# Routing of seven batches inside attention, and weight parts and a down product moved from the front into the first expert stage

## The edit

The norm, turn and gate products of seven batches instead of four (`EARLY`) are done inside attention's block; they are spread over its last two batches and its tail, and the copy of a turned batch is a step of its own. In the front one batch is left to normalise, turn and gate. The ranking's steps are placed between the gatings of the shared expert, low parts 8 to 11 and the last down product with its add are issued in the expert stage, the token list and the slot list are separate steps, and GpSimd waits before its first gather for the tokens and for the end of the listing products, in the first layer for the slots too; in the second layer the slots are waited for before the first scatter. The shared expert's buffers are allocated beside the weights, and its down products alternate between two PSUM banks.

```diff
+    early_bank = lambda c: m.banks[:, (1, 1, 0, 7, 4, 5, 6)[c], :]
...
                     w.early_norm(p)
+                    if p == 1:
+                        w.early_turn(0)
+                    if p == 2:
+                        w.early_copy(0)
+                    if p == 3:
+                        w.early_turn(1)
+                if b == B - 1:
+                    if p == 0:
+                        w.early_norm(4)
+                        w.early_copy(1)
+                        w.early_turn(2)
+                    if p == 1:
+                        w.early_copy(2)
+                        w.early_gates(0)
+                        w.early_gates(1)
+                    if p == 2:
+                        w.early_gates(2)
+                    if p == 3:
+                        w.early_norm(5)
         last = NQ * B - 1
+        w.stats(B - 2)
+        w.early_norm(6)
         w.take_out(last)
-        w.early_turn(0)
+        w.early_turn(3)
+        w.early_copy(3)
         w.rows(last)
-        w.early_turn(1)
+        w.early_turn(4)
+        w.early_copy(4)
         w.collect(last)
+        w.early_gates(3)
         w.turn_y(B - 1)
         w.copy_y(B - 1)
-        w.early_turn(2)
+        w.early_turn(5)
+        w.early_copy(5)
+        w.early_gates(4)
         w.project(B - 1)
-        w.early_turn(3)
-        for c in range(EARLY):
-            w.early_gates(c)
-        w.stats(B - 2)
+        w.early_turn(6)
+        w.early_copy(6)
+        w.early_gates(5)
+        w.early_gates(6)
         for s in range(S):
             w.add(B - 1, s)
...
                 pe.wait_ge(v_ready, min(b + 3, B))
+                if b == B - 2:
...
             def early_turn(self, c):
                 if c == 0:
+                    pe.wait_ge(ms_ready, B)
+                elif c == 1:
+                    pe.wait_ge(early_turned, 1)
+                elif c == 2:
+                    pe.wait_ge(x1_done, B - 2)
+                elif c == 3:
                     pe.wait_ge(exp_done, 2 * NQ * B)
                 pe.wait_ge(early_normed, c + 1)
                 for kb in range(KB):
                     for s in range(S):
-                        last = pe.transpose(m.banks[:, 4 + c, (kb * S + s) * P:(kb * S + s + 1) * P],
+                        last = pe.transpose(early_bank(c)[:, (kb * S + s) * P:(kb * S + s + 1) * P],
                                             k.xn[:, S * c + s, kb * P:(kb + 1) * P], m.ident[:])
                 last.then_inc(early_in, 1)
 
             def early_gates(self, c):
                 if c == 0:
                     pe.wait_ge(first_here, 16 * (3 + KB + len(k.weights[1][1])))
-                    pe.wait_ge(ms_ready, B)
-                pe.wait_ge(early_turned, c + 1)
+                pe.wait_ge(early_turned, max(c + 1, 2))
                 gate_products(pe, m, k, c)
 
         first = PE(None)
...
 
-            def early_turn(self, c):
+            def early_copy(self, c):
                 act.wait_ge(early_in, c + 1)
-                act.activation(k.xt[:, c].rearrange("p k t -> p (k t)"), m.banks[:, 4 + c, :], ACT.Copy).then_inc(early_turned, 1)
+                act.activation(k.turned(c).rearrange("p k t -> p (k t)"), early_bank(c), ACT.Copy).then_inc(early_turned, 1)
...
 
-EARLY = 4
+EARLY = 7
...
 
-    def rows(self):
+    def tokens(self):
         t, dve, then, k = self.t, self.dve, self.then, self.k
         dve.wait_ge(t.named, 1)
         then(dve.tensor_scalar(k.token_of[:], t.named_psum, float(TOK), None, ALU.add))
+        k.tokens_known = (t.step, self.done)
+
+    def slots(self):
+        t, dve, then, k = self.t, self.dve, self.then, self.k
         then(dve.scalar_tensor_tensor(out=t.unused[:], in0=t.named_psum, scalar=0.0, in1=t.neg_spare[:],
                                       op0=ALU.is_equal, op1=ALU.mult))
         dve.wait_ge(t.planed, 1)
         then(dve.scalar_tensor_tensor(out=t.unused[:], in0=t.plane_psum, scalar=float(TOK), in1=t.unused[:],
                                       op0=ALU.mult, op1=ALU.subtract))
-        then(dve.scalar_tensor_tensor(out=k.slot_of[:], in0=t.unused[:], scalar=2.0 * TOK, in1=t.named_psum,
-                                      op0=ALU.add, op1=ALU.add))
-        k.rows_known = (t.step, self.done)
+        dve.scalar_tensor_tensor(out=k.slot_of[:], in0=t.unused[:], scalar=2.0 * TOK, in1=t.named_psum,
+                                 op0=ALU.add, op1=ALU.add).then_inc(t.slotted, 1)
 
     def weigh(self):
...
     sem = lambda name: nc.alloc_semaphore(f"{v.tag}r_{name}")
-    th, s1, h = (sb(n, [P, 2, HSB * S * P]) for n in ("th", "s1", "h"))
-    result = m.banks[:, 7, :]
+    result = lambda c: m.banks[:, 7 if c % 2 else 0, :]
 
     @block.sync
...
             pe.wait_ge(h_done, c + 1)
-            at_least(pe, added, c)
-            shared_down(pe, k, result, h[:, c % 2]).then_inc(down_done, 1)
+            at_least(pe, added, c - 1)
+            if c == 4:
+                pe.wait_ge(*k.slots_known)
+            shared_down(pe, k, result(c), h[:, c % 2]).then_inc(down_done, 1)
 
         up(0)
-        turn(4)
-        turn(5)
-        gates(4)
+        turn(7)
         up(1)
+        gates(7)
         down(0)
-        gates(5)
-        turn(6)
-        gates(6)
-        turn(7)
         up(2)
-        gates(7)
+        pe.wait_ge(added, 1)
+        rank.count(pe)
         down(1)
-        for c in range(2, FRONT - 1):
-            up(c + 1)
-            if c == 2:
-                rank.count(pe)
-            elif c == FRONT - 2:
-                rank.list(pe)
-            down(c)
-        down(FRONT - 1)
+        up(3)
+        down(2)
+        up(4)
+        pe.wait_ge(added, 3)
+        rank.list(pe)
+        up(5)
+        down(3)
+        down(4)
+        pe.wait_ge(h_done, FRONT)
+        k.last_down = lambda pe: down(LAST)
 
     @block.scalar
...
         act.preload_act_table(ACT.Exp)
-        for n in range(3):
+        for n in range(4):
             take_high(n)
         tanh(0)
-        take_x(4)
-        take_x(5)
-        take_high(3)
+        take_x(7)
         take_high(4)
+        take_high(5)
         tanh(1)
-        take_high(5)
+        rank.lay_out(act)
+        rank.exponentials(act)
+        tanh(2)
         take_high(6)
-        take_x(6)
         take_high(7)
-        take_x(7)
-        take_high(8)
-        take_high(9)
-        tanh(2)
-        rank.lay_out(act)
         tanh(3)
-        rank.exponentials(act)
-        take_high(10)
-        take_high(11)
+        rank.negate(act)
         tanh(4)
-        rank.negate(act)
-        for c in range(5, FRONT):
-            tanh(c)
+        for n in range(8, k.all_parts):
+            take_high(n)
+        tanh(5)
 
     @block.vector
...
+
+        norm(7)
         take_low(dve, 0)
         take_low(dve, 1)
         gated(0)
-        for n in range(2, 5):
-            take_low(dve, n)
-        gated(1)
-        add(0)
-        for n in range(5, 10):
-            take_low(dve, n)
-        gated(2)
+        take_low(dve, 2)
+        take_low(dve, 3)
         dve.wait_ge(logits_in, B - EARLY)
         dve.tensor_copy(k.logits[:], m.banks[:, 1, 0:NT * E].rearrange("p (t e) -> p e t", e=E)).then_inc(logits_ready, 1)
         dve.wait_ge(logits_ready, 1)
@@ -1247,22 +1274,35 @@
         steps.choose(0)
         steps.choose(1)
         steps.pair()
-        add(1)
-        gated(3)
-        add(2)
+        gated(1)
+        add(0)
         steps.place()
         steps.positions()
+        gated(2)
+        add(1)
+        steps.tables()
+        add(2)
+        gated(3)
+        steps.experts()
+        steps.tokens()
         gated(4)
+        steps.slots()
+        take_low(dve, 4)
+        take_low(dve, 5)
+        gated(5)
+        take_low(dve, 6)
+        take_low(dve, 7)
+        steps.weigh()
         add(3)
-        steps.tables()
-        gated(5)
-        steps.experts()
-        steps.rows()
-        take_low(dve, 10)
-        take_low(dve, 11)
         add(4)
-        steps.weigh()
-        add(5)
+
+        def remaining(dve, n):
+            if n == 0:
+                add(LAST)
+            for part in range(k.up_parts + 2 * n, k.up_parts + 2 * n + 2):
+                take_low(dve, part)
+
+        k.remaining = remaining
 
 
...
         w.turn_x(1)
+        w.rest(0)
         w.pick(0)
         w.up(0)
         w.pick(1)
         w.turn_x(2)
+        w.rest(1)
         for t in range(NTL):
             if t + 1 < NTL:
...
 
-        pool.wait_ge(*k.rows_known)
+        pool.wait_ge(*k.tokens_known)
+        pool.wait_ge(*k.tables_read)
+        if r:
+            pool.wait_ge(*k.slots_known)
         if k.stored:
             pool.wait_ge(k.stored, k.all_stored)
         for t in range(GB):
@@ -1433,6 +1479,8 @@
                 gather(t + GB)
             if t >= SCATTER_LAG:
                 done = t - SCATTER_LAG
+                if done == 0 and not r:
+                    pool.wait_ge(*k.slots_known)
```

(36 more changed lines are left out.)

## What the kernel has to compute

```python
x = x + attention(layernorm(x))          # 16 heads, softmax over both axes, then @ W
xt = layernorm(x)                        # 2048 tokens x 256
logits = xt @ gate_w.T                   # the router, 4 experts
probs = softmax(logits); topk_weight, topk_idx = top_k(probs, 2)
y = sum over e of combine[:, e] * (silu(xt @ w1[e].T) * (xt @ w3[e].T)) @ w2[e].T    # hidden 512
y = y + (silu(xt @ sw1.T) * (xt @ sw3.T)) @ sw2.T                                    # shared expert, hidden 256
x = x + y
# second layer: RWKV time mixing on layernorm(x), then a second mixture with 8 experts
```

## Where the time went without the edit

| | |
|---|---|
| median of 3 runs | 732.92 us (732.75 to 733.7) |
| profiled execution, its own time | 731.65 us |
| its span in the trace | 729.7 us |
| TensorE busy | 660.3 us (90% of the span) |
| VectorE busy | 518.9 us (71%) |
| ScalarE busy | 349.0 us (48%) |
| TensorE's mean granted clock | 0.952 |
| turning one batch, 4 matmuls, in the front | 0.60 to 0.63 us |
| adding one batch of the shared expert, VectorE | 0.69 us |
| VectorE idle before the first gating instruction of a tile (35 tiles) | 83.2 us in all |

### Its profile

How to read it: one execution, slowest core, us unless ns; L and a number is a source line. 1 busy time by engine, 2 the same in 40 slices (tenths; PEclk the granted TensorE clock), 3 DMA queues, 4 the chain that set the end, 5 groups by cost and what they waited for, 6 DMA issues and landing times. The chain is left out here.

```text
span 729.7 us, 13761 instructions
## 1 busy us (share of the span) xinstructions
PE 660.3 (90%) x4339; PEld 538.6 (74%) x4339; DVE 518.9 (71%) x1087; ACT 349.0 (48%) x735; POOL 337.1 (46%) x326
## 2 busy tenths in 40 slices
PE   8989999879989999999997999999988679999950
PEld 6656666568868888888886888888877348888840
DVE  5878888957865555544444699998782868888847
ACT  1767777736403333333333565554552844554420
POOL 4977767510053344334224255555331066777530
PEclk9999999998999999999999999999976799999985
DMA  6900000101013111111106940000010022333229
GB/s 197 337 2 3 1 2 15 45 11 53 1 56 105 58 59 51 52 58 55 34 22 206 363 146 2 1 0 1 30 58 30 1 65 76 101 101 102 78 81 311
DMA packets 37185, 54.23 MB, mean 74 GB/s; under 512 B 6644, under 2 KB 28918, under 8 KB 36982
## 3 DMA queue, kind: packets, MB, share of 16 engines
q1 hardware_dynamic: 27832, 31.78, 13.0%
q0 software_dynamic: 7104, 19.41, 8.5%
q10 hardware_dynamic: 2176, 2.10, 0.9%
HBM read 37.28 MB, written 15.99 MB: 73 GB/s over the span
## 5 line engine op out<-in xcount | busy, mean ns | idle before, releaser
L1926 PE MATMUL banks<-r_xt,r_w_mixed 128*128 128x256 f32 x384 | 84.9, 380 | 0.7 <-ACT r_xt L2023 0.7
L1577 DVE SCALAR_TENSOR_TENSOR f0x_s<-f0x_th,banks 128x512 f32<-128x512 f32 x35 | 24.1, 687 | 83.2 <-ACT f0x_th L1536 83.2
L1437 POOL DMA_INDIRECT f_y<-f0x_yout,f_slot_of x35 | 34.5, 984 | 99.6 <-ACT f0x_yout L1552 99.6
L1926 PEld LDWEIGHTS banks<-r_xt,r_w_mixed 128*128 128x128 f32 x384 | 72.1, 189 | 11.0 <-ACT r_xt L2023 1.0
L1536 ACT ACTIVATE f0x_th<-banks 128x512 f32<-128x512 f32 x35 | 21.0, 600 | 86.9 <-PE banks L1488 86.9
L1423 POOL DMA_INDIRECT f0x_xg<-f_xn,f_token_of x35 | 34.9, 996 | 55.7 <-DVE f_slot_of L1046 44.3
L659 DVE TENSOR_REDUCE a_ssum<-a_e 128x6 f32<-128x1536 f32 x32 | 56.0, 1748 | 1.3 <-ACT a_e L526 1.0
L1488 PE MATMUL banks<-f_w_hi,f0x_xt_hi 128*128 x140 | 55.4, 396 | 0.9 <-DVE f0x_xt_lo L1571 0.9
L1488 PE MATMUL banks<-f_w_lo,f0x_xt_hi 128*128 x140 | 55.6, 397 | 0.0
L1423 POOL DMA_INDIRECT f1x_xg<-f_xn,f_token_of x39 | 40.6, 1041 | 32.4 <-DVE f_slot_of L1046 19.3
L1488 PE MATMUL banks<-f_w_hi,f0x_xt_lo 128*128 x140 | 55.2, 394 | 0.0
(11 more groups left out here) (368 smaller groups left out, 1895.9 us busy)
## 6 DMA issues: line engine op xcount, KB each, us to landing
f_w_lo<-in_f_w13T SPq DMA_DIRECT2D x4, 2048.0 KB, 11.1
r_y<-f_y SPq DMA_DIRECT2D x16, 256.0 KB, 4.9
f_w_lo<-in_f_w2T SPq DMA_DIRECT2D x4, 512.0 KB, 15.1
f_xn<-f_rows_normed SPq DMA_DIRECT2D x8, 256.0 KB, 2.1
f_b<-in_f_b SPq DMA_DIRECT2D x1, 2048.0 KB, 10.1
f_w_lo<-in_f_w2T SPq DMA_DIRECT2D x2, 1024.0 KB, 11.9
f_xn<-r_y SPq DMA_DIRECT2D x8, 256.0 KB
f1c_y<-f_y SPq DMA_DIRECT2D x8, 256.0 KB, 7.8
```

The lines of the kernel that those rows point to most:

```text
L1437: pool.indirect_dma_start(k.y_dram, bass.IndirectOffsetOnAxis(ap=k.slot_of[:, done:done + 1], axis=0), yout[:, done % YB, :], None).then_i ...
L1577: dve.scalar_tensor_tensor(out=s1[:, t % 2, :], in0=th[:, t % 2, :], scalar=1.0, in1=glu_part, op0=ALU.add, op1=ALU.mult).then_inc(s1_done, 1)
L1926: last = pe.matmul(bank(1 + kind)[:, eb * T:(eb + 1) * T], r.w_mixed[:, kind, j // KB, j % KB, eb * P:(eb + 1) * P], xt[:, b % 2, j % KB, ...
```

## On the chip

The kernel now needs 0.76% less time.

The changed kernel takes 727.01 us (726.7 to 728.09, 5 runs) beside 732.92 us for the kernel before (731.37 to 733.7, 5 runs): a ratio of 0.9924, with a 95% interval of 0.9911 to 0.9937. That is 4.6 to 6.5 us less.

A forecast was written before the change was run, and what follows sets the result against it. The start of the first expert matmul was taken to bound the kernel, VectorE being nearly full before it. Terms -7.5 + 3 + 0.5 = -4 us, plus about half a microsecond for the clock, gave 728.4 us, range 725.3 to 731.5.

The forecast's parts named there:

- The front: Front of the first expert layer: VectorE leaves about 43 us after it began, first expert matmul starts 7.5 us earlier.
- the replay: The front's new order played through with the earlier timeline's durations; it put the first expert matmul 7.5 us earlier.
- The low clock behind the listing: TensorE in the front: without the 2.17 us wait before the listing, the low clock should go, about half a microsecond.
- Attention: Attention's last two batches: added turns and gate products, and a later last projection, cost together 3 us.
- The first tiles: First two expert tiles: four low parts and the add, 5.4 us of VectorE, cost at most 0.5 us.
- The sum: Whole kernel: -7.5 + 3 + 0.5 = -4 us, with about half a microsecond for the clock: 728.4 us.
- the three stretches: The end of attention, the front of the first expert layer and its 35 expert tiles, whose times add up.
- The opposing case: Attention's loop takes 4.7 us more, its tail 1 us, low parts delay first tiles 3 us: 734 us; slower had chance 0.08.

## Afterwards

### Why the prediction was right

**The main cause: the first expert matmul comes sooner because the front of the first mixture is 6.4 to 7.1 us shorter** (51.35 and 51.46 us from its first matmul to the first expert matmul in two traces before, 44.94 and 44.36 in two after), against 2.7 us that attention's end costs and 0.5 us lost in the first tiles. It takes two things together. The routing of more batches inside attention and the new order of the front bring the ranking's last step from 44.3 to 32.9 us after the front's start, 6.9 us of it by the routing and 4.5 by the order; and moving low parts (low halves of the expert weights, made by VectorE) and the last down product behind the front clears VectorE at its end. With the moved parts put back, the ranking was as early (32.5 us) but the front 50.5 us long, and the kernel took 736.0 us. With only the parts moved, VectorE was free but the gathered rows came no sooner, the front was 51.1 us long, and the kernel took 731.6 us. With the parts moved and the new order, but the routing as before, the front was 50.3 us long and the kernel took 730.8 us. None of these three shortens the front by more than 1 us; all together shorten it by 6.4 to 7.1. Beside the two medians of the changed kernel (727.0 and 725.1 us), leaving the routing as before costs 3.8 to 5.7 us, and putting the moved parts at the very end of the front costs 9.0 to 10.9. The new order by itself and the second PSUM bank for the down products were not tested alone.

Point by point:

- *The front: 7.5 us less, by replaying the new order with the durations of the trace before.* Right in kind, measured 6.4 and 7.1, but its size is in part luck. VectorE finished the front's work 43.8 and 43.2 us after its start, where 43 had been forecast. What was left out is that the last down product must wait for the add of batch 3, which stood behind two low parts and the weighting on VectorE: TensorE idled 2.43 us there. And the up product behind the listing took 5.22 us instead of 3.68, at a low clock that had been forecast to be gone. Together these two cost 3.9 us. In the trace with the two low parts issued in VectorE's idle time before them, neither was there, and the front was 41.0 us long: 10.3 us shorter than before, not 7.5. So other steps came out about 2.8 us shorter than in the replay, and that hid most of what it had left out. One can be seen: the front's first up product, at the low clock in every trace, took 6.50 and 6.57 us before, 5.75 and 5.35 after, and 5.14 in that variant. The rest stays open, as the prediction gives the replay's outcome and not its steps.
- *The low clock behind the listing goes with the wait before the listing, half a microsecond.* This step failed. The wait of 2.17 us before the listing was gone, and the up product behind it still took 5.22 and 5.00 us in the two traces of the changed kernel and 5.02 us with the moved parts back. It took 3.68 us in the two variants with the routing as before and with two low parts issued earlier, which have the same listing. The trace shows no idle time of TensorE before it in any of the five. So the fall doesn't need the wait. Whether the wait makes it likelier stays open: behind it the clock fell in three of three traces, without it in three of five.
- *Attention: 3 us more.* Measured 2.7 us: the front starts at 166.16 us, and at 163.49 us with attention as before, both with the same short fall of the clock at 44 us. The pair of gate products costs 1.05 us of it, as had been forecast (1.1). The traces also show what sets the end. The front begins 8.1 to 8.5 us after attention's last projection starts, in both kernels (153.74 and 162.20 us before, 157.96 and 166.16 after): behind the projection stand adds and statistics on VectorE and the block's barrier, and TensorE idles 2.6 us there before and 4.1 after. In the kernel before all gate products stood behind the projection, in the shadow of that work: in the trace of the changed kernel with attention as before they took 4.40 us instead of 3.63, and the front still started 8.49 us after the projection. So attention's cost is what delays its last projection, which starts 2.9 us later than before once the fall at 44 us (1.4 us) is taken off.
- *The first tiles: at most 0.5 us for four low parts and the add.* Measured 0.54 us, from the first expert matmul to the transposition of the third tile's gated rows.
- *The sum: 4 us less, 728.4 us with the clock.* Up to the third tile the changed kernel was 1.9 us ahead in the first pair of traces and 4.7 in the second. A fall of the clock at 44 us, far ahead of the change, struck the changed kernel in the one (1.4 us) and the kernel before in the other (0.9 us). Without it the three stretches give 2.7 - 6.4 + 0.5 = -3.2 us in the first pair and 2.7 - 7.1 + 0.5 = -3.9 in the second, beside a forecast of -4. The spans differ by 4.5 and 4.6 us, the medians by 5.9 and, when both kernels were timed again, by 7.4. So 2 to 4 us of the medians' gain do not come from the stretches that the change touches, and the forecast doesn't explain them. In the first pair 2.1 us lie at the start of the second layer's token mixing, where the granted clock was 0.57 before and 1.00 after; in the second trace of the changed kernel it fell to 0.62 there too, and behind the third tile that pair changes by less than 0.1 us in all. Unaltered, the kernel before took between 730.6 and 734.6 us from run to run, and the changed one between 723.2 and 728.1. The mean granted clock of the fastest runs was 0.955 before and 0.961 and 0.962 after, so fewer falls may be a part of the gain. How much of it is chance, and how much a shift of where the falls strike, stays open.

The opposing case, 734 us with all turns and gates paid in full and the first tiles held up by 3 us, did not come: of the 4.7 us of turns and gates, 2.7 were paid, and the first tiles lost 0.54 us.

### What to carry to other kernels

When a serial chain (here the router's logits, ranking, list and gather) and a full engine both end at the same point, relieving one of them measures as next to nothing (0.2 to 1.0 us of the front here); only both together show (6.4 to 7.1 us), so test a part by taking it out of the whole change as well as by making it alone. In a replay of a new order, follow not only each engine's sum of durations but every buffer that is freed by another engine: one add behind two low parts cost 2.43 us of TensorE here. Before work is moved into another stage, look for what ends that stage: gate products behind attention's last projection cost nothing, and of the 4.7 us of turns and gates moved into attention 2.7 were paid. Work moved to a later stage is nearly free if the engine idles there in pieces of its size (4.7 us of low parts and an add cost 0.54 us in tiles where VectorE waits 2.3 us each, 78.3 us in 34 waits). And if unaltered kernels differ by 2 us between two sets of runs, as the changed one did here (727.0 and 725.1 us), read a gain of that size from the trace and not from the time.

### What the runs showed of the hardware

- The granted clock can fall to its lower level, 1.2 of 2.4 GHz, where the trace shows no idle time of TensorE: behind 48 listing products of 35 columns, that take 3.6 us in a row, the next up product took 5.22, 5.00 and 5.02 us in three traces and 3.68 in two others, of variants with the same products in that place. The Trainium skill, in "TensorE: Matmul & The Clock Gate", section "Part 1: The HAM clock gate", says that the gate follows how busy TensorE was of late, and that the instants at which it looks aren't tied to the kernel's start; the traces are in line with the second, since single places, at 44 us and at the start of the token mixing, changed between two executions of one kernel. The same section of the Trainium skill gives idle time as the cause of a fall; here the products before the fall were short ones, 75 ns from one to the next, without a gap that the trace shows. Whether the array worked all that time, the trace does not say.
- Such falls cost 0.9 to 1.5 us each where they strike: 1.5 us at that up product, 1.5 at a down product at the start of the token mixing (3.35 and 3.38 us in two traces, 1.89 in others), 1.4 and 0.9 us at 44 us. Two executions of one kernel can have them in different places and end within 0.2 us of each other, so that two traces alone do not say what a change of this size is worth.
